# A LoRA feed-forward kernel: ScalarE and VectorE take their work in TensorE's order, the gathers of B wait for x, and row numbers take four operations

## The chip, the core and the metric

One core of a Trainium2 chip runs the whole kernel. The metric is the device time of one execution in microseconds (us). The engines are named as the profile names them: PE (TensorE), DVE (VectorE), ACT (ScalarE), POOL (GpSimd) and SP (SyncE, which here only issues transfers).

## What is computed

Eight sequences of 128 tokens (x is 8 x 128 x 512, float32) go through a gated feed-forward layer in which every sequence has its own low-rank adapter, then through a quantized linear layer, and are added to x:

```python
def lora_add(base, inp, A, B):
    Ab = A[layer_idx][lora_indices]
    Bb = B[layer_idx][lora_indices]
    t = jnp.einsum('bri,bni->bnr', Ab, inp)
    return base + jnp.einsum('bor,bnr->bno', Bb, t) * SCALE
gate = lora_add(jnp.einsum('bnh,fh->bnf', x, W_gate), x, A_gate, B_gate)
up = lora_add(jnp.einsum('bnh,fh->bnf', x, W_up), x, A_up, B_up)
act = jax.nn.silu(gate) * up
down = lora_add(jnp.einsum('bnf,hf->bnh', act, W_down), act, A_down, B_down)
...
w = (weight_q - zero_point) * scale          # per group of 128 inputs
x = x + down @ w.T + bias
```

H is 512, F is 1376, the rank R is 16. The index of an adapter (`itok_B_2_6`, one per sequence) is data, so the rows of A and B are gathered by indirect transfers whose row numbers are worked out on the chip.

## The kernel before, in words

Every float32 product is made from two parts: an operand v is split into `v_hi` (v rounded, by ACT) and `v_lo` (v minus `v_hi`, by DVE), and PE does three products, hi x hi, hi x lo and lo x hi. So each piece of weights, tokens or activations passes ACT, then DVE, then PE.

F is cut into 11 tiles (`FT`) of 128, of which tile 1 (`SHORT`) has 96 real columns; its free 32 columns hold the rows of A, so that the same matmuls that make this tile also make t = A x. The tokens come in 2 halves of 512. A unit u is one tile and one half: units 0 to 3 are (tile 0, half 0), (tile 1, half 0), (tile 0, half 1), (tile 1, half 1), and from unit 4 on tile u // 2 and half u % 2. Each unit has a PSUM bank for gate and one for up.

PE's program is written out by hand: nine warm-up matmuls; `first_units` (tile 0, both halves, while x and its weights come in), with `turn_a` (transposes of the gathered A, `a_nat`, L713) between; `short_unit` (L729) for tile 1, whose last piece of half 0 raises `t_done`; `adapters(0)` and `adapters(1)` (L753, L757), which add B t to the first two units and so need `b_stack` and `t_stack`; the rest of `short_unit` for half 1; `weights(4)` (L744) and `adapters(2)` to `adapters(4)`; then for every unit from 5 on `weights(u)`, `adapters(u)` and projections of finished activations (`project_act`, L768 and L770). After unit 5 stands `pe.wait_ge(act_done, 4)`, which wants the activation of unit 3 before `project_act(0)`. Then follow the down projection (L819, L829) and the last layer (L852).

ACT and DVE have matching lists, made of the same parts:

- `b_part(j)`: ACT makes `b_hi` from the gathered B of tile j (L376), DVE makes `b_stack` (L505). There is one `b_hi`, so the next one waits for the `b_stack` before it. Tiles 0 to 2 (`EARLY` is 3) come with the gathers of `b_early`, tiles 3 to 10 with those of `b_late`.
- `t_part(h)`: DVE masks t out of PSUM (L524), ACT makes three parts of `t_stack` from it (L391, L392), DVE the fourth (L529).
- `w_part(j)`: `w_hi` and `w_lo` of tile j (L370, L498).
- `silu_part`/`up_part` (L399, L540) and `act_part` (L404, L546) of a unit: the activation and its two parts.

After unit 1 the lists alternate in one loop over u: silu, then `b_part(j + 2)` for an even u or `w_part(j + 2)` for an odd one, then `act_part`; at u = 2 that is `b_part(3)`, the first that needs `b_late`.

POOL issues the indirect transfers one after another (L327): `a_nat`, 4 of `b_early` (one per pair of sequences), 8 of `ad_raw` (A of the down projection), 4 of `b_late`, one of `bd_nat`. All need row numbers from DVE (`number_rows`, L567 to L589). SP issues the plain loads (L238 to L247): x in eight pieces with the first tile's weights between, `w_raw` of tile 1, then it waits for `b_early` before tile 2, 3 and 4; tile 5 waits for `w_lo` of tile 2.

Of the kernel before, what the change touches and what calls it, by code (L numbers as in the profile page):

```python
# [32 lines left out]
def adaln_ffn(nc, x, x_t, idx, w_gu, a_gu, b_early, b_late, a_dn, b_dn, w_dn, w_tail, wq, zs, bias, out):  # L33
    x_flat = x.rearrange("b t h -> (b t) h")
    out_flat = out.rearrange("b t h -> (b t) h")
    idx_row = idx.rearrange("(a b) -> a b", a=1)

    with ExitStack() as ctx:
# [50 lines left out]
        idx_all = at("idx_all", "act", [P, NB], I32, small)  # L89
        ids_f = at("ids_f", "act", [P, NB], F32, small + 32)  # L90
        ids = at("ids", "act", [P, NB], U32, small + 64)
        pcol = at("pcol", "act", [P, 1], F32, small + 96)
        rows_f = at("rows_f", "act", [P, PAIRS + 1], F32, small + 128)
        rows = at("rows", "act", [P, PAIRS + 1], U32, small + 160)
        idx_f = at("idx_f", "act", [P, NB], F32, small + 192)
        own = at("own", "act", [P, NB], F32, small + 224)
        picked = at("picked", "act", [P, PAIRS + 1, NB], F32, small + 256)
        sums = at("sums", "act", [P, PAIRS + 1], F32, small + 416)
# [205 lines left out]
        def _(pool):  # L304
# [4 lines left out]
            pool.wait_ge(own_made, 1)  # L309
            nc.gpsimd.affine_select(out=own[:, :], in_=own[:, :], compare_op=ALU.is_ge, fill=0.0, base=0,  # L310
                                    pattern=[[-R, NB]], channel_multiplier=1).then_inc(own_made, 1)
            pool.wait_ge(own_made, 2)
            nc.gpsimd.affine_select(out=own[:, :], in_=own[:, :], compare_op=ALU.is_ge, fill=0.0, base=R - 1,
                                    pattern=[[R, NB]], channel_multiplier=-1).then_inc(own_made, 1)
# [46 lines left out]
        def _(act):  # L361
# [51 lines left out]
            act.dma_start(idx_all[:, :], idx_row.broadcast_to([P, NB])).then_inc(idx_landed, 16)  # L413
# [12 lines left out]
            w_part(2)  # L426
            b_part(0)
            b_part(1)
            t_part(0)

            for u in range(UNITS):
                j = u // 2
                silu_part(u)
                if j + 2 < FT and u != 1:
# [7 lines left out]
                if u == 1:  # L442
                    t_part(1)
# [43 lines left out]
        def _(dve):  # L487
# [76 lines left out]
            def number_rows():  # L564

                dve.wait_ge(idx_landed, 16)
                nc.vector.tensor_copy(idx_f[:, :], idx_all[:, :]).then_inc(picked_made, 1)  # L567
# [6 lines left out]
                for p in range(PAIRS):
                    pair = idx_f[:, 2 * p:2 * p + 2].unsqueeze(1).broadcast_to([P, NB // 2, 2])
                    nc.vector.tensor_tensor(picked[:, p, :].rearrange("p (c e) -> p c e", e=2), pair,
                                            own[:, :].rearrange("p (c e) -> p c e", e=2), ALU.mult
                                            ).then_inc(picked_made, 1)
# [2 lines left out]
                dve.wait_ge(picked_made, PAIRS + 2)
                nc.vector.tensor_reduce(out=sums[:, :], in_=picked[:, :, :], axis=mybir.AxisListType.X, op=ALU.add
                                        ).then_inc(rows_made, 1)
                dve.wait_ge(rows_made, 1)
                dve.wait_ge(ranks_made, 1)
                nc.vector.tensor_tensor(rows_f[:, :], sums[:, :], ranks_t[:, 0:1].broadcast_to([P, PAIRS + 1]), ALU.add
                                        ).then_inc(rows_made, 1)
# [331 lines left out]
```

## Time and profile before

| | us |
|---|---|
| median of three runs | 243.28 (242.06 to 243.92) |
| the profiled execution, its own time | 243.33 |
| its span, from the first to the last instruction | 241.3 |
| PE busy | 232.5 (96% of the span) |
| DVE busy | 101.0 (42%) |
| ACT busy | 79.9 (33%) |
| POOL busy | 47.2 (20%) |

Times in the rows count from the start of the span. PE, ACT, DVE and POOL run in the order of their own programs; an engine's idle time stands in brackets with what released it. A gather's row on POOL is the time in which its transfer is prepared, not that of the data; the time to landing counts from the start of the issue until its semaphore is raised. The granted clock of PE is 1.00 at 2.4 GHz and 0.50 at 1.2 GHz.

### The profile page before, as it was taken

What the parts mean: (1) busy time and instruction counts of PE and PEld (TensorE: products, weight loads), DVE (VectorE), ACT (ScalarE), POOL (GpSimd) and SP (SyncE); (2) the same over time, 40 slices, a digit from 0 to 9 for tenths busy, and PEclk for the clock granted to TensorE, in tenths of its full rate; (3) what the DMA queues carried; (4) which work ended last, traced back from release to release, by engine and by line L of the source; (5) the groups of instructions that cost most, each with busy time, mean ns of one, the idle gap of its engine ahead of it and who ended that gap; (6) DMA issues with size and microseconds to landing.
All of it is one profiled execution on the core that took longest, in us unless ns stands there. A gap on an engine that the chain in (4) does not pass through costs nothing.

```text
span 241.3 us, 2878 instructions
## 1 busy us (share of the span) xinstructions
PE 232.5 (96%) x1130; PEld 197.1 (82%) x1130; DVE 101.0 (42%) x146; ACT 79.9 (33%) x120; POOL 47.2 (20%) x49
## 2 busy tenths in 40 slices
PE   8989679999999999999999999999999999999995
PEld 7769668888888888888888888888888888888885
DVE  3972757695233344644444222167520711103222
ACT  5762374873222223533333222274300500000000
POOL 3677730000000000000000000003992001950000
PEclk9999959999999999999999999999999999999999
DMA  5997899058020203000000000185520003601232
GB/s 180 382 259 259 282 246 227 9 175 277 9 87 0 87 0 119 14 0 0 3 0 0 0 3 0 20 327 217 198 87 0 0 3 107 241 0 44 91 124 92
DMA packets 9164, 25.15 MB, mean 104 GB/s; under 512 B 1344, under 2 KB 2240, under 8 KB 8640
## 3 DMA queue, kind: packets, MB, share of 16 engines
q1 hardware_dynamic: 7408, 18.88, 22.7%
q0 software_dynamic: 1312, 5.83, 9.3%
q10 hardware_dynamic: 432, 0.27, 0.4%
q8 instruction: 9, 0.15, 0.3%
q14 instruction: 3, 0.02, 0.0%
HBM read 22.61 MB, written 2.10 MB: 102 GB/s over the span
## 4 chain that ended last, share of the span: by engine, by line
PE 86%; DMA 5%; ACT 2%; DVE 2%; issue 2%; POOL 2%; ACTq 0%
PE gate_ps L744 19%; PE up_ps L744 19%; PE gate_ps L819 11%; PE up_ps L819 11%; PE gate_ps L852 4%; PE up_ps L852 3%; DMA b_raw<-in_b_early,rows 3%; PE gate_ps L753 2%; PE td_ps L852 2%; PE up_ps L753 2%; PE td_ps L768 2%; PE td_ps L770 2%; PE up_ps L757 2%; PE gate_ps L757 2%; DMA w_raw<-in_w_gu 2%
## 5 line engine op out<-in xcount | busy, mean ns | idle before, releaser
L540 DVE TENSOR_TENSOR actf<-up_ps,silu 128x512 f32<-128x512 f32 (+1 forms) x21 | 14.5, 690 | 64.0 <-ACT silu L399 58.5
L399 ACT ACTIVATE silu<-gate_ps 128x512 f32<-128x512 f32 (+1 forms) x21 | 12.5, 596 | 71.3 <-PE gate_ps L757 71.3
L347 POOL CAST wq_val<-wq_int 128x512 f32<-128x512 int32 x4 | 4.9, 1226 | 134.4 <-DVE wl_lo L659 134.4
L744 PE MATMUL gate_ps<-xt_hi,w_hi 128*128 128x512 f32 x72 | 19.6, 394 | 0.0
L744 PE MATMUL gate_ps<-xt_lo,w_hi 128*128 128x512 f32 x72 | 19.3, 390 | 0.0
L744 PE MATMUL up_ps<-xt_lo,w_hi 128*128 128x512 f32 x72 | 19.3, 390 | 0.0
L744 PE MATMUL up_ps<-xt_hi,w_hi 128*128 128x512 f32 x72 | 19.3, 390 | 0.0
L546 DVE TENSOR_TENSOR act_lo<-actf,act_hi 128x512 fp32r<-128x512 f32 (+1 forms) x22 | 15.0, 684 | 3.4 <-ACT act_hi L404 3.4
L744 PEld LDWEIGHTS gate_ps<-xt_lo,w_hi 128*128 128x128 f32 x72 | 13.5, 188 | 3.0
L744 PEld LDWEIGHTS gate_ps<-xt_hi,w_hi 128*128 128x128 f32 x72 | 13.5, 188 | 3.0
L744 PEld LDWEIGHTS up_ps<-xt_lo,w_hi 128*128 128x128 f32 x72 | 13.5, 188 | 2.8
L744 PEld LDWEIGHTS up_ps<-xt_hi,w_hi 128*128 128x128 f32 x72 | 13.5, 188 | 2.8
L404 ACT CAST act_hi<-actf 128x512 fp32r<-128x512 f32 (+1 forms) x22 | 13.6, 618 | 5.8 <-DVE actf L540 5.6
L505 DVE SCALAR_TENSOR_TENSOR b_stack<-b_hi,lo_rows,b_raw 96x1024 fp32r<-96x1024 f32 x11 | 14.1, 1279 | 2.6 <-ACT b_hi L376 2.6
L744 PE MATMUL up_ps<-xt_hi,w_lo 128*128 128x512 f32 x54 | 15.2, 389 | 0.0
L744 PE MATMUL gate_ps<-xt_hi,w_lo 128*128 128x512 f32 x54 | 15.2, 389 | 0.0
L358 POOL TENSOR_TENSOR res<-res,bias_t 128x512 f32<-128x512 f32 x8 | 10.0, 1290 | 22.1 <-DMA res<-in_x 22.1
L498 DVE TENSOR_TENSOR w_lo<-w_raw,w_hi 128x1024 fp32r<-128x1024 f32 x9 | 11.0, 1222 | 6.3 <-ACT w_hi L370 6.3
L753 PE MATMUL gate_ps<-t_stack,b_stack 96*128 96x256 f32 (+1 forms) x42 | 9.0, 299 | 3.9 <-ACT t_stack L392 3.9
L753 PEld LDWEIGHTS gate_ps<-t_stack,b_stack 96*128 96x128 f32 (+1 forms) x42 | 8.2, 199 | 5.7 <-issue 4.1
L376 ACT CAST b_hi<-b_raw 96x1024 fp32r<-96x1024 f32 x11 | 11.4, 1040 | 1.6 <-DVE b_stack L505 1.6
L744 PEld LDWEIGHTS gate_ps<-xt_hi,w_lo 128*128 128x128 f32 x54 | 10.1, 188 | 2.1
(169 smaller groups left out, 454.1 us busy)
## 6 DMA issues: line engine op xcount, KB each, us to landing
w_raw<-in_w_gu SPq DMA_DIRECT2D x10, 512.0 KB, 3.9
wd_raw<-in_w_dn SPq DMA_DIRECT2D x4, 640.0 KB, 4.9
x_raw<-in_x_t SPq DMA_DIRECT2D x8, 256.0 KB, 5.3
zs_in<-in_zs SPq DMA_DIRECT2D x4, 512.0 KB, 5.2
res<-in_x SPq DMA_DIRECT2D x8, 256.0 KB, 4.4
out_y<-res SPq DMA_DIRECT2D x7, 256.0 KB, 2.1
wq_int<-in_wq SPq DMA_DIRECT2D x1, 1024.0 KB, 5.5
wl_raw<-in_w_tail SPq DMA_DIRECT2D x4, 192.0 KB, 4.3
```

The costliest lines, as they stand in the source:

```text
L358: nc.gpsimd.tensor_tensor(res[:, n, :], res[:, n, :], bias_t[:, :], ALU.add).then_inc(biased, 1)
L376: nc.scalar.copy(b_hi[0:KL, :, :], b_raw[0:KL, :, j, :]).then_inc(b_hied, 1)
L399: nc.scalar.activation(silu[0:m, u % 2, :], unit_ps[u][0][0:m, :], ACT.Silu).then_inc(silu_done, 1)
L404: nc.scalar.copy(toks(act_hi, j, h)[0:m], by_pair(actf[0:m, u % 2, :])).then_inc(act_hied, 1)
L498: nc.vector.tensor_tensor(w_lo[:, w_slot(j), :, :, :], w_raw[:, j % 3, :, :, :], w_hi[:, w_slot(j), :, :, :].bitcast(F32), SUB).then_inc(w ...
L505: nc.vector.scalar_tensor_tensor(out=b_stack[0:KL, :, j, :], in0=b_hi[0:KL, :, :].bitcast(F32), scalar=lo_rows[0:KL, 0:1], in1=b_raw[0:KL, ...
L540: nc.vector.tensor_tensor(actf[0:m, u % 2, :], unit_ps[u][1][0:m, :], silu[0:m, u % 2, :], ALU.mult).then_inc(act_done, 1)
L546: nc.vector.tensor_tensor(toks(act_lo, j, h)[0:m], by_pair(actf[0:m, u % 2, :]), toks(act_hi, j, h)[0:m].bitcast(F32), SUB).then_inc(act_l ...
L744: mm(ps[:, :], w[:, w_slot(j), k, g, :], v[:, k, cols_of(h)], start=n + k == 0, stop=False)
L753: last = mm(ps[0:m, p * PT:(p + 1) * PT], b_stack[0:KL, 2 * h + p, j, g * P:g * P + m], t_stack[0:KL, g, h * HALF + p * PT:h * HALF + (p + ...
L819: mm(ps[:, :], w[s][:, i, :], toks(v, LONG[i], h), start=n + i == 0, stop=False)
L852: last = mm(ps[:, cols], v[:, t, n * P:(n + 1) * P], w[:, t, cols], start=c == 0, stop=c == 3 * KT - 1)
```

## The change

Three things change; PE's program is the same.

1. ACT and DVE. `w_part(2)` stands behind `b_part(0)`, `b_part(1)` and `t_part(0)`, and the first two units' activations are written out by hand, with `t_part(1)` ahead of `b_part(2)`. From unit 2 on the loop is as it was.
2. POOL. The gathers of `b_early` wait for the last piece of x (`x_landed[7]`). Every gather behind them in POOL's program is behind that wait too. The two preparations of `own` are gone.
3. Row numbers. The host lays the indices out per partition (13 numbers each), so that DVE needs one multiply-add and one conversion for `rows`, and the same for `ids`: 4 operations in place of 11.

```diff
             act.dma_start(w_raw[:, 0, 0, :, :], w_gu[0][:, 0]).then_inc(first_landed[0], 16)
-            act.dma_start(idx_all[:, :], idx_row.broadcast_to([P, NB])).then_inc(idx_landed, 16)
+            act.dma_start(idx_all[:, :], idx).then_inc(idx_landed, 16)
...
-            pool.wait_ge(rows_made, 3)
+            pool.wait_ge(rows_made, 2)
             gather(a_nat[:, :, :].rearrange("p c m -> p (c m)"), a_gu, rows[:, PAIRS:PAIRS + 1], a_landed)
+            pool.wait_ge(x_landed[2 * KT - 1], 16)
             for p in range(PAIRS):
                 gather(b_raw[0:KL, p, 0:EARLY, :].rearrange("p j m -> p (j m)"), b_early, rows[0:KL, p:p + 1],
                        b_landed[0])
...
@@ ACT
-            w_part(2)
             b_part(0)
             b_part(1)
             t_part(0)
-
-            for u in range(UNITS):
+            w_part(2)
+            silu_part(0)
+            silu_part(1)
+            act_part(0)
+            act_part(1)
+            t_part(1)
+            b_part(2)
+
+            for u in range(2, UNITS):
...
@@ DVE, number_rows
-                nc.vector.tensor_copy(idx_f[:, :], idx_all[:, :]).then_inc(picked_made, 1)
...
+                dve.wait_ge(ranks_made, 1)
+                nc.vector.scalar_tensor_tensor(out=rows_f[:, :], in0=idx_all[:, 0:PAIRS + 1], scalar=float(R),
+                                               in1=ranks_t[:, 0:1].broadcast_to([P, PAIRS + 1]), op0=ALU.mult,
+                                               op1=ALU.add).then_inc(rows_made, 1)
...
+                dve.wait_ge(rows_made, 1)
+                nc.vector.tensor_copy(rows[:, :], rows_f[:, :]).then_inc(rows_made, 1)
...
@@ DVE
-            w_part(2)
             b_part(0)
-            b_part(1)
             dve.wait_ge(mask_made, 4)
             t_part(0)
-
-            for u in range(UNITS):
+            b_part(1)
+            up_part(0)
+            w_part(2)
+            up_part(1)
+            t_part(1)
+            b_part(2)
+            act_part(0)
+            act_part(1)
+
+            for u in range(2, UNITS):
```

ACT's instructions behind the four of A (L385), before: `w_hi` of tile 2, two of B, then t of half 0 (`t_val_61`), and later t of half 1 (`t_val_62`).

```order
L370 CAST w_hi<-w_raw 128x1024 [waits w_landed2]
L376 CAST b_hi<-b_raw 96x1024 [waits b_early_landed]
L376 CAST b_hi<-b_raw 96x1024 [waits b_stacked,b_early_landed]
L391 CAST t_stack<-t_val_61 32x512 [waits t_masked] x2
L392 CAST t_stack<-t_val_61 32x2x512
L399 ACTIVATE silu<-gate_ps 128x512 [waits gate_done]
L376 CAST b_hi<-b_raw 96x1024 [waits b_stacked,b_early_landed]
L404 CAST act_hi<-actf 128x2x256 [waits act_done]
L399 ACTIVATE silu<-gate_ps 96x512 [waits gate_done]
L404 CAST act_hi<-actf 96x2x256 [waits act_done]
L391 CAST t_stack<-t_val_62 32x512 [waits t_masked] x2
L392 CAST t_stack<-t_val_62 32x2x512
```

The same place in the changed kernel (its line numbers are lower by 11):

```order
L365 CAST b_hi<-b_raw 96x1024 [waits b_early_landed]
L365 CAST b_hi<-b_raw 96x1024 [waits b_stacked,b_early_landed]
L380 CAST t_stack<-t_val_61 32x512 [waits t_masked] x2
L381 CAST t_stack<-t_val_61 32x2x512
L359 CAST w_hi<-w_raw 128x1024 [waits w_landed2]
L388 ACTIVATE silu<-gate_ps 128x512 [waits gate_done]
L388 ACTIVATE silu<-gate_ps 96x512 [waits gate_done]
L393 CAST act_hi<-actf 128x2x256 [waits act_done]
L393 CAST act_hi<-actf 96x2x256 [waits act_done]
L380 CAST t_stack<-t_val_62 32x512 [waits t_masked] x2
L381 CAST t_stack<-t_val_62 32x2x512
L365 CAST b_hi<-b_raw 96x1024 [waits b_stacked,b_early_landed]
```

`w_hi` of tile 2 moved behind t of half 0, and B of tile 2 (the last `b_hi` here) behind t of half 1. The next two on ACT are in both kernels silu of unit 2 and `b_part(3)`.

DVE's instructions behind the four of A (L517), before:

```order
L498 TENSOR_TENSOR w_lo<-w_raw,w_hi 128x1024 [waits w_hied]
L505 SCALAR_TENSOR_TENSOR b_stack<-b_hi,lo_rows,b_raw 96x4x256 [waits lo_rows_set,b_hied]
L505 SCALAR_TENSOR_TENSOR b_stack<-b_hi,lo_rows,b_raw 96x4x256 [waits b_hied]
L524 TENSOR_TENSOR t_val_61<-gate_ps,mask_t 32x512 [waits t_done,mask_made]
L524 TENSOR_TENSOR t_val_61<-up_ps,mask_t 32x512
L529 TENSOR_TENSOR t_stack<-t_val_61,t_stack 32x512 [waits t_hied] x2
L540 TENSOR_TENSOR actf<-up_ps,silu 128x512 [waits unit_done,silu_done]
```

And in the changed kernel:

```order
L498 SCALAR_TENSOR_TENSOR b_stack<-b_hi,lo_rows,b_raw 96x4x256 [waits lo_rows_set,b_hied]
L517 TENSOR_TENSOR t_val_61<-gate_ps,mask_t 32x512 [waits t_done,mask_made]
L517 TENSOR_TENSOR t_val_61<-up_ps,mask_t 32x512
L522 TENSOR_TENSOR t_stack<-t_val_61,t_stack 32x512 [waits t_hied] x2
L498 SCALAR_TENSOR_TENSOR b_stack<-b_hi,lo_rows,b_raw 96x4x256 [waits b_hied]
L533 TENSOR_TENSOR actf<-up_ps,silu 128x512 [waits unit_done,silu_done]
L491 TENSOR_TENSOR w_lo<-w_raw,w_hi 128x1024 [waits w_hied]
L533 TENSOR_TENSOR actf<-up_ps,silu 96x512 [waits unit_done,silu_done]
```

`w_lo` of tile 2 moved from the head to behind the first activation, and t of half 0 ahead of the second `b_stack`.

POOL's transfers in the changed kernel, behind its preparations:

```order
L315 DMA a_nat<-in_a_gu,rows 128x1024 [waits rows_made]
L315 DMA b_raw<-in_b_early,rows 96x768 [waits x_landed7]
L315 DMA b_raw<-in_b_early,rows 96x768 x3
L315 DMA ad_raw<-in_a_dn,ids 128x176 [waits ids_made]
L315 DMA ad_raw<-in_a_dn,ids 128x176 x7
L315 DMA b_raw<-in_b_late,rows 96x2048 x4
L315 DMA bd_nat<-in_b_dn,rows 128x512
```

The order of the gathers is that of before; the wait for `x_landed7` is new, and 16 more transfers stand behind the one that waits.

## Rows read from the trace of the kernel before

**Rows 1.** The page, busy time of each engine.

```profile
PE 232.5 (96%) x1130; PEld 197.1 (82%) x1130; DVE 101.0 (42%) x146; ACT 79.9 (33%) x120; POOL 47.2 (20%) x49
```

**Rows 2.** Chain of waits, 12 to 56 us: start, us, what.

```profile
12.92 6.20 DMA b_raw<-in_b_early,rows
...
19.14 3.65 DMA w_raw<-in_w_gu
...
25.04 1.29 DVE b_stack L505
...
28.80 0.70 DVE t_val L524
```

**Rows 3.** Timeline of PE: start, us, line, operation, out<-in, idle before.

```profile
15.05 1.06 PE L713 MATMUL td_ps<-ident,a_nat 128*128 128x128 f32 x8 [1.16 <-DMA a_nat<-in_a_gu,rows]
...
26.88 1.12 PE L729 MATMUL td_ps<-xt_hi,sh_hi 128*128 128x256 f32 x8
...
37.54 1.09 PE L744 MATMUL gate_ps<-xt_hi,w_hi 128*128 128x512 f32 x4
...
50.87 0.39 PE L768 MATMUL td_ps<-act_hi,ad_st 128*128 128x512 f32 x1
```

**Rows 4.** Stretches: us, busy of PE, PEld, DVE, ACT, POOL, PEclk, DMA share, GB/s.

```profile
28.00:31.93 3.93, 0.01 (x1) 0.04 (x1) 3.37 (x5) 2.27 (x3) 3.01 (x4) 0.76 1.00 264
31.93:37.54 5.61, 5.61 (x27) 5.36 (x27) 3.12 (x4) 2.94 (x5) 0.38 (x1) 0.56 1.00 241
42.55:43.97 1.42, 1.42 (x12) 1.30 (x10) 0.00 (x0) 0.74 (x2) 0.00 (x0) 1.00 0.06 12
```

**Rows 5.** Timeline of DVE, the first and last operation of the row numbers.

```profile
5.69 0.17 DVE L567 CAST idx_f<-idx_all 128x8 f32<-128x8 int32 x1
...
6.83 0.17 DVE L589 CAST rows<-rows_f 128x5 uint32<-128x5 f32 x1
```

**Rows 6.** Timeline of SP and POOL, the issues.

```profile
5.49 0.43 SPq L238 DMA_DIRECT2D x_raw<-in_x_t  x1
...
25.15 0.33 SPq L244 DMA_DIRECT2D w_raw<-in_w_gu  x1
...
7.30 1.33 POOL L327 DMA_INDIRECT a_nat<-in_a_gu,rows  x1 [4.05 <-DVE rows L589]
8.94 0.94 POOL L327 DMA_INDIRECT b_raw<-in_b_early,rows  x1 [0.31 <-issue]
...
15.40 1.77 POOL L327 DMA_INDIRECT ad_raw<-in_a_dn,ids  x1 [0.30 <-issue]
...
24.15 1.78 POOL L327 DMA_INDIRECT ad_raw<-in_a_dn,ids  x1 [0.30 <-issue]
26.24 0.91 POOL L327 DMA_INDIRECT b_raw<-in_b_late,rows  x1 [0.30 <-issue]
27.46 0.92 POOL L327 DMA_INDIRECT b_raw<-in_b_late,rows  x1 [0.30 <-issue]
...
29.89 0.90 POOL L327 DMA_INDIRECT b_raw<-in_b_late,rows  x1 [0.31 <-issue]
```

**Rows 7.** Time to landing (last number, us) of transfers issued at 5.49, 26.24, 29.89.

```profile
x_raw<-in_x_t SPq DMA_DIRECT2D x1, 256.0 KB, 5.9
...
b_raw<-in_b_late,rows POOLq DMA_INDIRECT x1, 6.8
...
b_raw<-in_b_late,rows POOLq DMA_INDIRECT x1, 12.7
```

**Rows 8.** Timeline of ACT and DVE, from tile 3's B to unit 3's activation.

```profile
43.72 1.04 ACT L376 CAST b_hi<-b_raw 96x1024 fp32r<-96x1024 f32 x1
...
48.20 0.68 DVE L540 TENSOR_TENSOR actf<-td_ps,silu 96x512 f32<-96x512 f32 x1
```

**Rows 9.** Timeline of DVE, two operations beside gathers that POOL prepares.

```profile
23.89 1.22 DVE L498 TENSOR_TENSOR w_lo<-w_raw,w_hi 128x1024 fp32r<-128x1024 f32 x1 [4.54 <-ACT w_hi L370]
...
27.49 1.28 DVE L505 SCALAR_TENSOR_TENSOR b_stack<-b_hi,lo_rows,b_raw 96x1024 fp32r<-96x1024 f32 x1 [1.18 <-ACT b_hi L376]
```

More of the change, by code:

```diff
@@ L35, in adaln_ffn @@
     out_flat = out.rearrange("b t h -> (b t) h")
-    idx_row = idx.rearrange("(a b) -> a b", a=1)
     with ExitStack() as ctx:
@@ L88, in adaln_ffn @@
         small = late + 2048
[L89 to L98, printed above, removed]
+        idx_all = at("idx_all", "act", [P, PAIRS + 1 + NB], I32, small)
+        ids_f = at("ids_f", "act", [P, NB], F32, small + 64)
+        ids = at("ids", "act", [P, NB], U32, small + 96)
+        pcol = at("pcol", "act", [P, 1], F32, small + 128)
+        rows_f = at("rows_f", "act", [P, PAIRS + 1], F32, small + 160)
+        rows = at("rows", "act", [P, PAIRS + 1], U32, small + 192)
         ranks = at("ranks", "act", [P, Q], F32, small + 448)
@@ L308, in _ @@
                            allow_small_or_imprecise_dtypes=True).then_inc(cols_made, 1)
[L309 to L314, printed above, removed]
             pool.wait_ge(mask_made, 1)
@@ L429, in _ @@
             t_part(0)
-            for u in range(UNITS):
+            w_part(2)
[6 more added lines that the diff above has]
+            for u in range(2, UNITS):
                 j = u // 2
                 silu_part(u)
-                if j + 2 < FT and u != 1:
+                if j + 2 < FT:
                     if u % 2 == 0:
@@ L441, in _ @@
                 act_part(u)
-                if u == 1:
-                    t_part(1)
                 if u == 2:
@@ L569, in number_rows @@
+                nc.vector.scalar_tensor_tensor(out=ids_f[:, :], in0=idx_all[:, PAIRS + 1:], scalar=float(P),
                                                in1=pcol[:, 0:1].broadcast_to([P, NB]), op0=ALU.mult, op1=ALU.add
                                                ).then_inc(ids_made, 1)
-                dve.wait_ge(picked_made, 1)
-                dve.wait_ge(own_made, 3)
-                nc.vector.tensor_tensor(picked[:, PAIRS, :], idx_f[:, :], own[:, :], ALU.mult).then_inc(picked_made, 1)
@@ L574, in number_rows @@
[L574 to L578, printed above, removed]
+                dve.wait_ge(rows_made, 1)
+                nc.vector.tensor_copy(rows[:, :], rows_f[:, :]).then_inc(rows_made, 1)
@@ L579, in number_rows @@
                 dve.wait_ge(ids_made, 1)
                 nc.vector.tensor_copy(ids[:, :], ids_f[:, :]).then_inc(ids_made, 1)
[L581 to L587, printed above, removed]
@@ L588, in number_rows @@
-                dve.wait_ge(rows_made, 2)
-                nc.vector.tensor_copy(rows[:, :], rows_f[:, :]).then_inc(rows_made, 1)
             for k in range(KT):
@@ L605, in _ @@
                 a_part(i)
-            w_part(2)
             b_part(0)
-            b_part(1)
             dve.wait_ge(mask_made, 4)
             t_part(0)
-            for u in range(UNITS):
+            b_part(1)
[7 more added lines that the diff above has]
+            for u in range(2, UNITS):
                 j = u // 2
                 up_part(u)
-                if j + 2 < FT and u != 1:
+                if j + 2 < FT:
                     if u % 2 == 0:
@@ L624, in _ @@
                 act_part(u)
-                if u == 1:
-                    t_part(1)
                 if u == 2:
@@ L892 @@
     zs = _np.stack([_np.asarray(inputs[n]).T for n in ('L0_ffn_zero_point', 'L0_ffn_scale')], axis=1)
+    idx = _np.asarray(inputs['itok_B_2_6'])
+    idx_all = _np.concatenate([_np.tile(_np.repeat(idx.reshape(PAIRS, 2).T, R, axis=0), (P // Q, 1)),
+                               _np.repeat(idx, R)[:, None], _np.tile(idx, (P, 1))], axis=1)
     laid = {
@@ L895 @@
         'x_t': x.reshape(2, HALF, KT, P).transpose(0, 2, 3, 1),
-        'idx': inputs['itok_B_2_6'],
+        'idx': idx_all,
         'w_gu': w_gu,
```

3 lines of the change are left out of this document (removed).

## The prediction, made before the changed kernel had run

> **What bounds the kernel now.** I read the page first: PE is busy for 232.5 of 241.3 us [rows 1], so nothing but PE's gaps and slow stretches can be won. The chain of waits shows where they are: from 31.93 on all of it is PE's. Before that it runs from the gather of `b_early` over the load of tile 2's weights and ACT and DVE to `t_stack` [rows 2]. PE's timeline and the table of stretches give three pieces:
>
> - 1.16 us before the transposes of A at 15.05, waiting for `a_nat` [rows 3].
> - 3.93 us from 28.00 to 31.93: PE has done its last piece of `short_unit` (begun at 26.88) and waits for `adapters(0)` [rows 3, 4].
> - The slow clock that follows. The mean granted clock is 0.76 in that wait and 0.56 in the 5.61 us after it, in which PE never rests: nearly all of it at 1.2 GHz [rows 4]. These 5.61 us hold `adapters(0)` and `adapters(1)` and 16 matmuls of `short_unit`. At the full clock the like pair (`adapters(2)`, `adapters(3)`) takes 1.42 us [rows 4], and 8 matmuls of `short_unit` follow each other in 0.96 (28.00 less 26.88 is 1.12 with the last one's tail, which counts once), so the same work is 1.42 + 1.92 = 3.34. The slow clock costs 5.61 - 3.34 = 2.27, say 2.3 us.
>
> Together 7.4 us: this is all that stands in front of PE up to 50.87, where `project_act(0)` begins [rows 3].
>
> **The change part by part.**
>
> Row numbers. The chain of small operations runs from 5.69 to 7.00 [rows 5], 11 of them; four, of which one pair depends on each other, end at about 6.1 by the same spacing. POOL's `a_nat` goes out 0.9 us earlier than 7.30 [rows 6], and DVE is free 0.8 us sooner. With no `b_early` traffic beside it `a_nat` should land more than the 1.16 us earlier that PE wants. Between 0 and 1.16 us are won, and I take 1.1.
>
> The order of ACT and DVE. `t_part(0)` began at 28.80 and PE started behind it at 31.93, 3.13 us [rows 2, 4]. It came late because DVE did `w_lo`, `b_stack`, `b_stack` first, and those waited for tile 2's weights, which SP asks for only when `b_early` has landed (19.14, 3.65 us to come) [rows 2]. Now t waits only for `b_stack` 0 and for PE's own `t_done`, some 3.9 us (four groups of 8) before PE's last `short_unit` piece ends; 3.1 fits into 3.9. The early gathers may land at 21 us instead of 19.12 without disturbing this, since ACT and DVE need 2.3 us for B of tile 0, and `t_done` comes at about 23. So the 3.93 wait is gone, and without it the 2.3 of slow clock too. `w_part(2)` now lies beside `adapters(0)`, `adapters(1)` and 16 matmuls (3.3 us); `w_lo` (1.22) [rows 9] is wanted 1.9 us after `weights(4)` begins and has about 2 us to spare. `t_part(1)` and `b_part(2)` (3.1 + 2.3) start with the second `t_done`, lie beside `weights(4)` (37.54 to 42.55, 5.0) and the two `adapters` behind it (1.42) [rows 3, 4], and just fit.
>
> By these parts alone PE would be at `project_act(0)` at 50.87 - 1.1 - 3.9 - 2.3 = 43.6.
>
> The wait for x. This is the part that I expect to decide. The last piece of x is issued at 5.49 and lands 5.9 later, at 11.4 [rows 6, 7]. `b_early` 0 went out at 8.94 [rows 6]; now it goes at 11.5, 2.55 later. Behind it POOL has 3 more of `b_early`, 8 of `ad_raw`, 4 of `b_late` and `bd_nat`, one after another, so `b_late` 0 moves from 26.24 to 28.8. The last of `b_late` was issued at 29.89 and landed 12.7 later, at 42.6; the first took 6.8 and landed at 33.0 [rows 6, 7]. The four landings lie (42.6 - 33.0) / 3 = 3.2 us apart, far more than the 1.2 between two issues: the 16 DMA engines are full (share 1.00 in both stretches) [rows 4]. The queue of transfers ahead of `b_late` runs dry earlier than POOL comes to it. So the landing moves with the first issue: 42.6 + 2.55 = 45.15. Tile 5's weights, asked for at 25.15 before [rows 6], are now asked for when `w_lo` of tile 2 is done, near 30, and share the engines with `b_late` as before. A little less is left over from tile 4, so I take 45.0.
>
> Who waits for it: ACT's `b_part(3)`, and behind it on ACT the high parts of unit 2 and of `ad_st`, silu of unit 3 and `w_part(3)`. Before, it ran at 43.72, 1.1 us after the landing, and hid it wholly; unit 3's activation, which releases `project_act(0)`, ended at 48.20 + 0.68 = 48.88, 5.16 later [rows 8], with PE arriving only at 50.87. Now ACT is there at about 36.5 (PE at 43.6, less a `weights` of 5.0 and some 2 us of `adapters`) and stands until 45.0. Unit 3's activation ends at 45.0 + 5.2 = 50.2. PE, ready at 43.6, waits 6.6 us for it. Everything won in front is swallowed: PE is at `project_act(0)` at 50.2 instead of 50.87, 0.7 us earlier.
>
> The clock again. A wait of 3.93 us brought PE to 1.2 GHz and cost 2.3 [rows 4]. A wait of 6.6 does the same: + 2.3, now at the start of `weights(6)`, where there is also nothing but PE to hide it.
>
> The Trainium skill, "TensorE: Matmul & The Clock Gate", Part 1, says that an idle PE falls back to half its clock and returns only after a stretch of steady work; the stretches show both levels here, and by that rule the price comes once for a long wait, not per microsecond. The sum goes by the 2.3 of the rows.
>
> **Sum:** -1.1 - 3.9 - 2.3 + 6.6 + 2.3 = +1.6. The profiled execution took 243.33, its span 241.3; so the span becomes 242.9 and the time 244.9. The median of the runs before is 243.28, the same within 0.05; 244.9 is 0.7% above it.
>
> **The unknown, bounded.** It is one number, the landing L of the last `b_late`: the time is 243.33 + (L + 5.2 - 50.87) + 2.3 = L + 200.0 (rounded) as long as PE waits long. L = 43.3 makes it equal to before. From below: two of the gathers between took 1.77 and 1.78 where an undisturbed one takes 0.91 to 0.94 [rows 6]. If neither is long, L is 45.0 - 1.7 = 43.3. From above, if as much again is added, 46.7.
>
> What makes them long: the gather of 24.15 lies on the `w_lo` of 23.89 (both inputs in SBUF), but the one of 27.46, 0.92 long, lies just as fully on the `b_stack` of 27.49 [rows 6, 9]. In the new order `w_lo` of tile 2 falls upon the first of `b_late`, so what it took from an `ad_raw` it may take from that one; the sum leaves that out. The Trainium skill, "SBUF — State Buffer", "Who interferes with whom", says that a DVE instruction with two SBUF inputs keeps a POOL instruction that reads SBUF waiting until it is done. By that rule the gather at 27.46 should have been long too and was not, so I give it little weight; with it one more gather would be 0.8 us longer and the time 245.7.
>
> **The rivals.**
>
> A. `b_late` is in time: PE's gain of 7.3 stands, 236.0. It needs L at or under 38.4. For it speaks only that less is queued on the DMA engines when POOL comes to `b_late`; against it stand the 3.2 us between landings, which alone put the last one 9.6 behind the first. Chance 0.08.
>
> B. POOL is quicker than before, since DVE's long subtractions fall elsewhere: L = 43.3, PE is released at 48.5 and has waited 4.9, time 243.3. A wait that short still loses the clock (3.93 did). Chance 0.13. If here the clock held, it would be 241.0, at the edge of 1% faster; with a still earlier landing it is beyond, a fifth of this case.
>
> C. The gathers become longer instead, beside the `sh_lo` subtractions that now lie on `b_early` and the `w_lo` on `b_late`: with two more that are 0.8 longer L is 46.7 and the time 246.7. From L = 45.7 on it is over 1% slower. Chance 0.13.
>
> D. The change does nothing in front, because `b_early` now lands after 22 and `b_stack` holds t back. Then PE waits in front as before, arrives late at `project_act(0)` and waits less there; the end is still set by L: 244.9 or, with two losses of clock, up to 247.2. Chance 0.04.
>
> **How the numbers follow.** My forecast has the chance 0.62: the case in which `b_late` sets PE's restart and the clock is lost once, by itself 243.3 to 246.0. The range 241.0 to 247.0 takes in B and most of C and D, and leaves out A and the far ends of C and D, about 0.14. What a measurement of this kernel can tell from no change is about 1%, that is 240.8 to 245.7. Over 1% faster: A and a fifth of B, 0.11. Over 1% slower: C, half of D and a sixth of the forecast, 0.25. Within 1%: 0.64.
>
> **What the profile of the changed kernel would show.** PE has no wait of a microsecond between 14 and 42. `adapters(0)` starts near 27, at clock 1.00. POOL's first `b_early` starts at 11.4 to 11.6, its first `b_late` near 28.8. ACT's `b_hi` after silu of unit 2 stands idle for some 8 us, released by the DMA of `b_late` near 45. PE has one wait of 6 to 7 us before L768's `project_act(0)`, released by DVE's `actf` of unit 3, and clock 0.50 for some 5 us behind it. If `b_late` lands before 41 the prediction is wrong to the fast side, and if the clock is whole behind that wait it is wrong by 2.3.

## The result, and the profile after

| | before | changed |
|---|---|---|
| median of four runs, us | 243.55 (242.06 to 243.92) | 246.73 (245.85 to 248.91) |
| profiled execution, us | 243.33 | 247.55 |
| its span, us | 241.3 | 245.4 |
| PE's mean granted clock | 0.986 | 0.979 |

The ratio is 1.0162, with a 95% interval of 1.0087 to 1.0236: 1.6% slower (the two medians alone give 1.3%). A later call gave 1.0131 (1.0097 to 1.0164) for the same kernel. Ratios, here and below, leave out runs that took over 1.5% longer than the fastest of the same kernel. The forecast was 244.9, 0.7% slower; the direction and the place are as forecast, the size is about twice that.

PE's timeline of the changed kernel, at the places of [rows 3]:

```profile
13.68 1.04 PE L697 MATMUL td_ps<-ident,a_nat 128*128 128x128 f32 x8
...
26.46 0.40 PE L737 MATMUL gate_ps<-t_stack,b_stack 96*128 96x256 f32 x2
...
52.23 0.80 PE L752 MATMUL td_ps<-act_hi,ad_st 128*128 128x512 f32 x1 [8.95 <-DVE actf L533]
...
54.10 1.91 PE L728 MATMUL gate_ps<-xt_hi,w_hi 128*128 128x512 f32 x4
...
60.85 0.40 PE L737 MATMUL gate_ps<-t_stack,b_stack 96*128 96x256 f32 x2
```

Both waits in front are gone: the transposes begin at 13.68 and `adapters(0)` at 26.46, without brackets. PE is ready for `project_act(0)` at 52.23 - 8.95 = 43.28; in the kernel before it was there at 50.87. Then it waits 8.95 us and is slow: a group of four matmuls that takes 1.09 elsewhere takes 1.91.

What ACT and DVE did meanwhile, at the places of [rows 8]:

```profile
35.47 0.60 ACT L388 ACTIVATE silu<-gate_ps 128x512 f32<-128x512 f32 x1 [1.15 <-PE gate_ps L741]
47.01 1.04 ACT L365 CAST b_hi<-b_raw 96x1024 fp32r<-96x1024 f32 x1 [10.95 <-DMA b_raw<-in_b_late,rows]
...
51.50 0.68 DVE L533 TENSOR_TENSOR actf<-td_ps,silu 96x512 f32<-96x512 f32 x1
```

ACT stands for 10.95 us at `b_part(3)`. From its start to the end of unit 3's activation it is 52.18 - 47.01 = 5.17 us; before it was 5.16.

POOL's and SP's issues, at the places of [rows 6], and the time to landing of the load issued at 29.61 and of the last gather of `b_late`:

```profile
6.35 1.41 POOL L315 DMA_INDIRECT a_nat<-in_a_gu,rows  x1 [3.11 <-DVE rows L567]
10.52 0.99 POOL L315 DMA_INDIRECT b_raw<-in_b_early,rows  x1 [2.76 <-DMA x_raw<-in_x_t]
...
28.00 0.92 POOL L315 DMA_INDIRECT b_raw<-in_b_late,rows  x1 [0.30 <-issue]
...
31.89 1.17 POOL L315 DMA_INDIRECT b_raw<-in_b_late,rows  x1 [0.30 <-issue]
...
29.61 0.33 SPq L238 DMA_DIRECT2D w_raw<-in_w_gu  x1
...
w_raw<-in_w_gu SPq DMA_DIRECT2D x1, 512.0 KB, 11.3
...
b_raw<-in_b_late,rows POOLq DMA_INDIRECT x1, 15.1
```

The first `b_late` goes out at 28.00 and the last lands at 31.89 + 15.1 = 47.0. The load of tile 5's weights, in the midst of the gathers, takes 11.3 us; in the kernel before, asked for at 25.15, it took about 4:

```profile
w_raw<-in_w_gu SPq DMA_DIRECT2D x1, 512.0 KB, 4.1
```

The stretches show DMA engines with nothing to do just ahead (27 to 28), and the clock at half behind the wait (columns as in [rows 4]):

```profile
27.00:28.00 1.00, 1.00 (x10) 0.93 (x8) 0.24 (x1) 0.76 (x2) 0.69 (x2) 1.00 0.00 0
...
48.00:50.00 2.00, 0.00 (x0) 0.00 (x0) 1.91 (x3) 2.00 (x5) 0.00 (x0) 0.50 0.00 0
50.00:52.00 2.00, 0.00 (x0) 0.00 (x0) 2.00 (x3) 1.36 (x2) 0.00 (x0) 0.50 0.01 4
```

The books: PE's restart is 52.23 instead of 50.87, 1.36 later; from there to `adapters(6)` it takes 60.85 - 52.23 = 8.62 instead of 5.94 (50.87 to 56.81), 2.68 more for the clock. Together 4.0 of the 4.1 us by which the span grew. `adapters(6)` in the kernel before:

```profile
56.81 0.40 PE L753 MATMUL gate_ps<-t_stack,b_stack 96*128 96x256 f32 x2
```

What stands behind `adapters(6)` took 186.5 to 186.7 us in this profile, in that of the kernel before and in those of e1, e3, e4, e5, e8, e9, e10, a2 and v2 below, so what they differ by lies in front of it.

### The profile page after: what moved, and what is told of

It reads as the page before. It is cut to its first block, busy times and chain, and to the rows that moved or that the text cites. A ratio compares the mean times of both kernels' runs of the same rounds, so it can differ in the third digit from the quotient of the medians.

```text
span 245.4 us, 2867 instructions
## 1 busy us (share of the span) xinstructions
PE 232.7 (95%) x1130; PEld 197.1 (80%) x1130; DVE 100.1 (41%) x138; ACT 80.0 (33%) x120; POOL 47.4 (19%) x47
## 2 busy tenths in 40 slices
DMA packets 9164, 25.15 MB, mean 103 GB/s; under 512 B 1344, under 2 KB 2240, under 8 KB 8640
## 3 DMA queue, kind: packets, MB, share of 16 engines
q1 hardware_dynamic: 7408, 18.88, 22.0%
## 4 chain that ended last, share of the span: by engine, by line
PE 78%; DMA 8%; POOL 7%; issue 2%; SPq 2%; DVE 2%; ACT 0%; DVEq 0%
PE gate_ps L728 17%; PE up_ps L728 16%; PE gate_ps L803 11%; PE up_ps L803 11%; DMA b_raw<-in_b_late,rows 6%; POOL ad_raw L315 4%; PE gate_ps L836 4%; POOL b_raw L315 3%; PE up_ps L836 3%; PE td_ps L752 2%; PE td_ps L754 2%; PE td_ps L836 2%; DMA x_raw<-in_x_t 2%; PE gate_ps L737 2%; PE up_ps L737 2%
## 5 line engine op out<-in xcount | busy, mean ns | idle before, releaser
L728 PE MATMUL gate_ps<-xt_hi,w_hi 128*128 128x512 f32 x72 | 20.4, 406 | 0.0
L728 PE MATMUL gate_ps<-xt_lo,w_hi 128*128 128x512 f32 x72 | 20.1, 402 | 0.0
L728 PE MATMUL up_ps<-xt_lo,w_hi 128*128 128x512 f32 x72 | 19.2, 389 | 0.0
L752 PE MATMUL td_ps<-act_hi,ad_st 128*128 128x512 f32 (+1 forms) x22 | 9.3, 422 | 8.9 <-DVE actf L533 8.9
L728 PEld LDWEIGHTS gate_ps<-xt_lo,w_hi 128*128 128x128 f32 x72 | 14.1, 196 | 3.2
L728 PEld LDWEIGHTS gate_ps<-xt_hi,w_hi 128*128 128x128 f32 x72 | 14.0, 196 | 3.2
L752 PEld LDWEIGHTS td_ps<-act_hi,ad_st 128*128 128x128 f32 (+1 forms) x22 | 4.4, 202 | 9.5 <-DVE actf L533 9.3
L728 PEld LDWEIGHTS up_ps<-xt_hi,w_lo 128*128 128x128 f32 x54 | 10.1, 188 | 2.1
```

Source lines behind the costliest of these rows:

```text
L728: mm(ps[:, :], w[:, w_slot(j), k, g, :], v[:, k, cols_of(h)], start=n + k == 0, stop=False)
L752: mm(td_ps[h][:, :], w, toks(act_hi, j, h)[0:m], start=j == 0, stop=False, skip_group_check=True)
```

## The experiments

In what follows L is the landing of the last `b_late`, and every ratio is to the kernel before, run on the same chip in the same call.

### Is it the gathers, and which part of the change holds them back?

`e1_no_x_wait`:

```diff
-            pool.wait_ge(x_landed[2 * KT - 1], 16)
```

> The changed kernel with POOL's wait for x taken out; nothing else. Theory (the landing L of the last b_late sets PE's restart; in the changed kernel's profile L is 47.0 and the execution 247.55, so time is L + 200.5): POOL starts b_early near 8.1 instead of 10.5, so b_late 0 goes out near 25.6 instead of 28.0 and L falls by the same 2.4 to 44.6; PE still waits some 6.5 us in front of project_act(0) and still loses its clock; time 245.1, about 1.6 to 2.4 under the changed kernel and 1.5 above the one before. Rival 1 (the new order of ACT and DVE is itself what loses, whatever the gathers do): no change, 246.7. Rival 2 (the wait for x is the whole loss, and without it the gain in front stands): PE's wait is gone and the time is 236 to 238.

Measured: ratio 1.0059 (1.0022 to 1.0095).

```profile
25.61 1.38 POOL L315 DMA_INDIRECT b_raw<-in_b_late,rows  x1 [0.30 <-issue]
...
43.88 1.04 ACT L364 CAST b_hi<-b_raw 96x1024 fp32r<-96x1024 f32 x1 [7.19 <-DMA b_raw<-in_b_late,rows]
...
49.10 0.79 PE L751 MATMUL td_ps<-act_hi,ad_st 128*128 128x512 f32 x1 [5.20 <-DVE actf L532]
```

`b_late` goes out 2.4 earlier, and PE's restart is again 5.2 behind ACT's `b_part(3)`. L fell by 3.1 rather than 2.4. The wait for x is about half of the loss; without it the rest of the change still gives no gain.

`e5_before_x_wait`, the kernel before with that one line added:

```diff
+            pool.wait_ge(x_landed[2 * KT - 1], 16)
```

> The kernel before with one line of the change: POOL's gathers of b_early wait for the last piece of x. Nothing else. Theory: b_late 0 goes out 1.6 to 2.5 later than 26.24, the last lands near 45, and project_act(0), which begins at 50.87 in the kernel before, has 2 us in hand: PE's restart is L + 5.2 = 50.2, so nothing is lost behind, a little is won or lost in front (a_nat sooner, b_early as late): 0 to 1 us around the kernel before, ratio 0.998 to 1.004. The loss of the whole change then comes from the wait and the new order together: the order moves PE's need for b_late 7 us forward, and the new wait behind it costs a second loss of clock. Rival (the wait for x alone costs what the whole change costs): 3 us slower, ratio 1.012 or more.

Measured: ratio 1.0058 (1.0036 to 1.0080), a little more than I expected.

```profile
31.84 0.77 PE L754 MATMUL gate_ps<-t_stack,b_stack 96*128 96x256 f32 x2 [4.91 <-ACT t_stack L393]
...
44.35 1.04 ACT L377 CAST b_hi<-b_raw 96x1024 fp32r<-96x1024 f32 x1
```

`b_part(3)` does not wait at all (no bracket), so behind nothing is lost, as expected. In front `a_nat` is in time and PE reaches its wait a microsecond earlier, but `t_stack` comes no sooner (31.84 against 31.93): the wait is 4.91 instead of 3.93, and in this execution the clock came back only near 38. `project_act(0)` begins at 51.50 instead of 50.87, and these 0.63 us are the whole difference between the two profiled executions.

`e9_rows_only`, the row numbers in four operations alone (ACT, DVE and POOL in the order of before, no wait for x):

```diff
+                nc.vector.scalar_tensor_tensor(out=rows_f[:, :], in0=idx_all[:, 0:PAIRS + 1], scalar=float(R),
...
-                nc.vector.tensor_reduce(out=sums[:, :], in_=picked[:, :, :], axis=mybir.AxisListType.X, op=ALU.add
```

> Only the third part of the change: row numbers in four operations, indices laid out per partition; ACT, DVE and POOL in the order of before, no wait for x. Theory: a_nat and all gathers go out 0.9 sooner, t_stack and with it PE's start come 0 to 0.9 sooner, and so the kernel gains 0 to 1 us: ratio 0.996 to 1.000. Rival: none of it reaches the path, 1.000.

Measured: ratio 0.9937 (0.9907 to 0.9968), a gain, and more than I had thought.

```profile
29.62 0.76 PE L728 MATMUL gate_ps<-t_stack,b_stack 96*128 96x256 f32 x2 [3.50 <-ACT t_stack L380]
...
49.28 0.39 PE L743 MATMUL td_ps<-act_hi,ad_st 128*128 128x512 f32 x1
```

The gathers begin 0.9 to 1.1 sooner and tile 2's weights are there at 20.50 instead of 22.8, so `adapters(0)` starts 2.3 sooner and `project_act(0)` 1.6 sooner. Why the weights gain more than the gathers do was not taken apart.

So the parts are: row numbers 0.6% faster; the wait for x 0.6% slower alone and 0.7 to 1.0% slower on top of the rest; the new order of ACT and DVE, which the run without the wait adds to the row numbers, 1.0059 / 0.9937 = 1.2% slower. These are differences of ratios from separate calls, each with an interval of 0.2 to 0.4% to either side. The order does what it was written for and loses, because it brings PE 7 us sooner to data that come no sooner, where it then stands long enough to lose its clock. The two profiles show it: `project_act(0)` begins at 49.28 in e9 and at 49.10 in e1, so that next to nothing is left of the gain in front, and e1 then takes 7.63 us to `adapters(6)` where e9 takes 5.94.

### What is in the transit of b_late?

`e3_w5_held`:

```diff
             for j in range(5, FT):
                 sp.wait_ge(w_loed, w_count(j - 3))
+                if j == 5:
+                    sp.wait_ge(b_landed[1], PAIRS * 16)
                 load_w(j)
```

> The changed kernel, but SP asks for tile 5's weights only when b_late has landed (they are wanted after 64). It takes away the transfer that in the changed kernel was issued at 29.6, in the middle of b_late, and took 11.3 us. Theory (the part of L that I had not counted, 47.0 instead of 45.0, is these weights sharing the engines with b_late, where before they had landed at 29.3): L falls by 1.5 to 2, to 45 to 45.5, and the time to 244.9 to 245.9. Rival (the late part of b_late is slow on some of the DMA engines by itself): L stays within 0.5 of 47.0 and the time within 0.6 of the changed kernel.

Measured: ratio 1.0094 (1.0055 to 1.0133).

```profile
28.20 0.91 POOL L317 DMA_INDIRECT b_raw<-in_b_late,rows  x1 [0.30 <-issue]
...
b_raw<-in_b_late,rows POOLq DMA_INDIRECT x1, 12.1
...
49.31 0.80 PE L754 MATMUL td_ps<-act_hi,ad_st 128*128 128x512 f32 x1 [5.91 <-DVE actf L535]
```

The first gather goes out at 28.20, as in the changed kernel, and the last lands 12.1 after its issue instead of 15.1, at 44.1. PE's wait falls from 8.95 to 5.91. One load of half a megabyte among the gathers costs them near 3 us between these two profiles, more than the 1.5 to 2 that I had expected.

`e8_no_x_w5_held` has both edits, of e1 and of e3.

> The changed kernel without POOL's wait for x and with tile 5's weights asked for only when b_late has landed. Theory: both effects on L add: 43.9 (without the wait) less 2 to 3 for the weights, 41 to 42; PE's wait in front of project_act(0) is 3 to 4 us, the clock is still lost; ratio to before 0.993 to 0.999. Rival (the two hide each other, L is bound by the DMA engines' load from 20 us on): L stays at 43.5 or more, ratio 1.004 or more.

Measured: ratio 0.9942 (0.9906 to 0.9978), but from half of the runs. The ten fall into two groups, five from 239.61 to 242.96, of which the ratio is made, and five from 243.55 to 244.56. The median of all ten is 243.25 beside 242.81 for the kernel before. The profiled execution, 243.55, is one of the slower group:

```profile
42.96 1.04 ACT L366 CAST b_hi<-b_raw 96x1024 fp32r<-96x1024 f32 x1 [7.05 <-DMA b_raw<-in_b_late,rows]
...
48.18 0.79 PE L753 MATMUL td_ps<-act_hi,ad_st 128*128 128x512 f32 x1 [5.06 <-DVE actf L534]
```

L is 42.9, between the 41 to 42 of the theory and the 43.5 of its rival, and PE waits 5.06 where I had 3 to 4. Here the held load is worth only 0.9 us beside e1. That the two effects add in full is not shown.

`a2_changed_again` is the changed kernel once more.

> The changed kernel once more, to stand beside the others on the same chip and to show how L and the time go together from execution to execution: L 45 to 47, ratio to before 1.009 to 1.02, and the execution at L plus 200 to 201.

Measured: 1.0131 (1.0097 to 1.0164).

```profile
29.37 0.91 POOL L315 DMA_INDIRECT b_raw<-in_b_late,rows  x1 [0.30 <-issue]
...
46.80 1.04 ACT L365 CAST b_hi<-b_raw 96x1024 fp32r<-96x1024 f32 x1 [11.02 <-DMA b_raw<-in_b_late,rows]
...
52.02 0.80 PE L752 MATMUL td_ps<-act_hi,ad_st 128*128 128x512 f32 x1 [9.02 <-DVE actf L533]
```

The execution took 246.45, L being 46.8. The first gather is 1.4 later than in the first profile and the last lands at nearly the same time. Tile 5's weights, asked for at 29.40 beside the first gather, took 4.2 us this time, not 11.3. From the first issue to the last landing it takes 19.0 and 17.4 us in the two profiles of the changed kernel and 18.3 in e1, where tile 5's weights lie among the gathers, but 15.9 in e3 and 16.4 in e8, where they are held back, and 16.4 in the kernel before, where they had landed at 29.3.

### Is the slow clock a cost of its own?

`e4_pe_filled`:

```diff
+                    pe.wait_ge(act_done, 3)
+                    for _ in range(36):
+                        mm(gate_ps[2][:, :], xt_hi[:, 0, 0:P], xt_hi[:, 0, 0:HALF], start=True, stop=True)
                     pe.wait_ge(act_done, 4)
```

> The changed kernel with 36 matmuls of 512 columns, whose result is thrown away, put into PE's wait ahead of project_act(0): about 8.4 us of work in a wait of 8.95. Nothing that the output needs is left out. Theory (behind the wait PE runs at 1.2 GHz for some 5.4 us and loses 2.7): the clock stays 1.00 behind the wait, and the time is 2.3 to 2.7 under the changed kernel, near 244.2, while L and PE's restart stay. Rival (the loss behind the wait is not the clock but ACT and DVE catching up): no change of time.

Measured: ratio 1.0073 (1.0036 to 1.0109), clock 1.00 throughout; this execution took 244.16.

```profile
51.52 0.50 PE L752 MATMUL td_ps<-act_hi,ad_st 128*128 128x512 f32 x1 [0.47 <-DVE actf L533]
```

PE's restart is 0.71 sooner than in the changed kernel's profile, and from it to `adapters(6)` PE takes 6.04 us instead of 8.62. So 2.58 of the 3.39 by which this execution is shorter are the clock, and matmuls whose result nobody reads brought them back. The Trainium skill, "TensorE: Matmul & The Clock Gate", Part 1, says that the clock is set by how busy PE has been recently. The rows agree.

The price is not a constant. Against 5.94 at the full clock the same stretch took 8.62 behind a wait of 8.95, but 7.83 behind 9.02 (a2), 7.63 behind 5.20 (e1), 8.18 behind 5.91 (e3) and 8.76 behind 5.06 (e8): 1.7 to 2.8 us for the clock, and not more behind the longer waits.

### Can the gain in front be kept?

`e2_late_first` moves the four gathers of `b_late` ahead of the eight of `ad_raw`:

```diff
+            for p in range(PAIRS):
+                gather(b_raw[0:KL, p, EARLY:FT, :].rearrange("p j m -> p (j m)"), b_late, rows[0:KL, p:p + 1],
+                       b_landed[1])
             pool.wait_ge(ids_made, 2)
```

> The changed kernel with POOL's four gathers of b_late moved ahead of the eight of ad_raw; the wait for x stays. Theory: b_late 0 goes out near 16 instead of 28.0 and L is near 36, before ACT comes to it at 36 to 37; ad_raw, issued from 21 to 31 instead, is in time for ACT's cast behind b_part(3). PE's wait of 8.95 us and the slow clock behind it (2.7) go, so the time is 247.5 - 9.0 - 2.7 = 236, with up to 2 us lost where tile 2's weights share the DMA engines with b_late and come late for weights(4): 236 to 238. Rival (the DMA engines' load, not POOL's order, holds b_late back): L moves by less than 4 us, PE still waits 5 us or more, 243 or above.

Measured: median 242.57 beside 242.50 for the kernel before, from 4 runs (240.37, 241.15, 244.00, 244.34; no interval, so no verdict on the time): in no run the time that the theory gave, and in the profile not the wait that its rival gave. The profile is that of 241.15.

```profile
30.04 1.04 ACT L359 CAST w_hi<-w_raw 128x1024 fp32r<-128x1024 f32 x1 [4.79 <-DMA w_raw<-in_w_gu]
...
32.36 2.08 PE L728 MATMUL gate_ps<-xt_hi,w_hi 128*128 128x512 f32 x4 [3.08 <-DVE actf L533]
...
41.40 1.04 ACT L365 CAST b_hi<-b_raw 96x1024 fp32r<-96x1024 f32 x1
```

`b_part(3)` no longer waits, so POOL's order did hold `b_late` back. Its first gather goes out at 15.99 and its last lands at 37.7. But tile 2's weights, asked for at 18.44 when `b_late` had begun, reach ACT at 30.04 instead of before 25.9, and the first activations stand behind them in ACT's program. PE waits 3.08 us at `weights(4)` instead, and loses its clock there.

`v1_interleaved` gives POOL the order a_nat, two of `ad_raw`, (wait for x) `b_early`, three of `ad_raw`, `b_late`, three of `ad_raw`, `bd_nat`, and holds two loads. SP works in the order of its program, so tile 5's load, which stands behind them, is held with them:

```diff
             load_w(2)
+            sp.wait_ge(b_landed[1], PAIRS * 16)
             sp.wait_ge(w_loed, w_count(0))
             load_w(3)
```

> The changed kernel with its 16 gathers in another order and two loads held back: on POOL two of ad_raw go into the wait for x, then come b_early, three more of ad_raw, b_late, the last three of ad_raw; SP asks for the weights of tiles 3 and 4 only when b_late has landed, so that tile 2's weights are alone on the DMA engines when b_early has come in. Theory (with b_late at hand when ACT comes to it, near 37, and no load of SP among the gathers, the gain in front stands): b_late 0 is issued near 20 and the last has landed by 37; PE has no wait over 1 us before 60 and keeps its clock; the time is the changed kernel's less 8.95 and 2.7, 235 to 237, ratio to before 0.965 to 0.975. Rival (POOL or the DMA engines can't bring b_late in so early, or tile 2's weights come late again as in the run with b_late first, where they took 11.3 us): PE waits 3 us or more somewhere and the time is 239 or above.

Measured: ratio 0.9720 (0.9690 to 0.9750), 236.5 us.

```profile
21.67 1.75 POOL L316 DMA_INDIRECT b_raw<-in_b_late,rows  x1 [0.30 <-issue]
...
38.52 1.05 ACT L370 CAST b_hi<-b_raw 96x1024 fp32r<-96x1024 f32 x1 [2.60 <-DMA b_raw<-in_b_late,rows]
...
43.75 0.50 PE L757 MATMUL td_ps<-act_hi,ad_st 128*128 128x512 f32 x1 [0.61 <-DVE actf L538]
```

L is 38.5, 1.5 later than I had expected, PE waits 0.61, and the clock stays 1.00. One of the six runs took 240.55.

`v2_loads_not_held` is the same with the loads where they were:

```diff
-            sp.wait_ge(b_landed[1], PAIRS * 16)
```

> The interleaved kernel (two gathers of ad_raw in the wait for x, b_early, three of ad_raw, b_late, three of ad_raw), but SP asks for the weights of tiles 3 and 4 right behind tile 2's, as in the changed kernel. Theory (a plain load that lies among the gathers of b_late costs b_late 1.5 to 2 us, as tile 5's weights did): the two loads add 3 to 3.5 to the landing of 38.45, L is 41.5 to 42, PE waits 3 to 4 us in front of project_act(0) and loses some of its clock; ratio to before 0.982 to 0.995. Rival (the order of the gathers alone did it): ratio 0.970 to 0.975, no wait.

Measured: ratio 1.0031 (0.9997 to 1.0065).

```profile
19.79 10.23 SPq L238 DMA_DIRECT2D w_raw<-in_w_gu  x4
...
44.04 1.04 ACT L369 CAST b_hi<-b_raw 96x1024 fp32r<-96x1024 f32 x1 [7.89 <-DMA b_raw<-in_b_late,rows]
...
49.26 0.79 PE L756 MATMUL td_ps<-act_hi,ad_st 128*128 128x512 f32 x1 [5.90 <-DVE actf L537]
```

L goes from 38.5 to 44.0, where I had expected 3 to 3.5 more. But it is three loads that lie in the transit here, not two: those of tiles 3 and 4 go out right behind tile 2's at 19.79, just ahead of the first `b_late` at 21.33, and tile 5's at 29.70, which v1 had held with them. From first issue to last landing it takes 22.7 us instead of 16.8, 5.9 more or 2.0 for each load. The order of the gathers alone does not give the gain; the loads have to be out of their way too. What holding the three loads would do with the changed kernel's own order was not run.

`v3_no_x_wait` is v1 without the wait for x:

> The interleaved kernel without the wait for x: a_nat, b_early, three of ad_raw, b_late, five of ad_raw; tiles 3 and 4 held back as there. It prices the wait for x where b_late does not bind. Theory: b_early begins at 8.2 instead of 11.1 but competes with x and a_nat, so PE waits 1.0 for a_nat as in the run without the wait; b_late comes earlier by 2 and is needed no sooner. Ratio 0.973 to 0.978 against 0.972: the wait for x is worth 0.5 to 1 us once the gathers behind it are in time. Rival (the wait for x is worth nothing anywhere): 0.972 or less.

Measured: ratio 0.9705 (0.9659 to 0.9750), 235.6 us, the lowest median, though its interval overlaps that of v1. PE has no wait of note from 12 to 60, not even for `a_nat`; in e1, with the same gathers up to there, that wait was 1.01. My theory that the wait for x is worth something once the rest is in time finds no support.

### What makes a gather on POOL long?

`e10_dve_pairs` adds four operations with both inputs in SBUF on DVE, where it stood idle:

```diff
+            for k in range(4):
+                if k:
+                    dve.wait_ge(dummy_done, k)
+                nc.vector.tensor_tensor(bias_t[:, :], x_raw[:, 1, k, :], xt_hi[:, k, HALF:NT].bitcast(F32), SUB
+                                        ).then_inc(dummy_done, 1)
```

> The changed kernel with four operations added on DVE behind the parts of A, near 17.8 to 20.9, where it stands idle: subtractions of 128x512 with both inputs in SBUF, into a place that is overwritten later. It is a look at POOL's gathers, not at the time. In the profiles so far every long gather fits one rule: it starts while such an operation runs on DVE and ends 0.82 us after that operation's end; with one input in PSUM (t_val, L517) the gather beside it stays at 0.95. Theory: the gathers of ad_raw that start between 17.8 and 20.9 last up to 0.69 longer, each ending 0.8 after an end of one of the added operations. Rival (the long ones come from the DMA rings or the place in the queue): the gathers there stay at 0.95 as in the changed kernel.

Measured, DVE and then POOL:

```profile
17.83 2.85 DVE L590 TENSOR_TENSOR bias_t<-x_raw,xt_hi 128x512 f32<-128x512 f32 x4
...
17.71 0.95 POOL L316 DMA_INDIRECT ad_raw<-in_a_dn,ids  x1 [0.30 <-issue]
18.98 1.08 POOL L316 DMA_INDIRECT ad_raw<-in_a_dn,ids  x1 [0.31 <-issue]
20.36 1.15 POOL L316 DMA_INDIRECT ad_raw<-in_a_dn,ids  x1 [0.30 <-issue]
```

The four take 0.72 each with their spacing, so they end near 18.5, 19.2, 20.0 and 20.7. The gather of 17.71 had begun before the first and took 0.95. That of 18.98 ended at 20.06 and that of 20.36 at 21.51, each 0.8 behind an end. In the changed kernel the one of 18.88 took 0.95. This kernel ran once (247.43 us), for a look at the gathers and not at the time.

## Why the prediction was right and wrong

**Right, by its steps.** The waits in front and their slow clock fall away: PE was ready at 43.28 where I had 43.6. The wait moves to `project_act(0)`, released by unit 3's activation, 5.17 us behind `b_part(3)` where I had 5.16, with ACT standing at `b_late`. The clock is lost there a second time (e4 shows it as a cost of its own). With that the sum needed L and the price of the clock.

**The step that failed** is the landing L of the last `b_late`: "Tile 5's weights ... share the engines with `b_late` as before", hence 45.0. It measured 47.0. The first of `b_late` went out at 28.0 rather than 28.8 (x had landed at 10.2, not 11.4), so the transit was 3 us longer than my 16.2, not shorter. In the kernel before these weights were asked for at 25.15 and had landed at 29.3, for the most part ahead of the gathers; now they lay in their midst. The run that holds them back lands its last `b_late` 2.9 sooner. The mechanism was right, the term was mis-sized by the one load that I had moved in words and not in the sum. The other profiles with the same place for that load have L at 46.8 (a2) and 46.3 (e4), also above 45.0. Of the 2.6 us by which the profiled execution missed 244.9, 2.0 are L and 0.4 the clock (2.7 where I had 2.3), and 0.2 are left over. That the clock term came so near is in part luck, since it lay anywhere from 1.7 to 2.8 in the profiles.

An estimate says how large the term should have been: from 34 to 44 the changed kernel's stretches show 217 to 274 GB/s, and at that rate 512 KB take about 2.2 us. That would have put L at 47.2.

**Row numbers.** I gave them no gain but the 1.1 us of `a_nat`. Alone they make the kernel 0.6% faster; in its profile tile 2's weights come 2.3 sooner.

**The long gathers.** I gave the rule of the Trainium skill ("SBUF — State Buffer", "Who interferes with whom") little weight, because the gather of 27.46 was short beside a `b_stack` with two inputs in SBUF. That was a misreading of [rows 6, 9]: the gather began 0.03 us before the operation. The same section says that whoever issues first has the shared pair of ports for the whole instruction and the other is blocked. For a gather that comes second the rows agree: 24.15 with 1.78 began 0.26 behind the `w_lo` of 23.89, and ends 0.82 behind its end at 25.11. In the changed kernel it fits too: the gather of 20.13 beside the `b_stack` of 19.78.

```profile
20.13 1.75 POOL L315 DMA_INDIRECT ad_raw<-in_a_dn,ids  x1 [0.30 <-issue]
...
19.78 1.28 DVE L498 SCALAR_TENSOR_TENSOR b_stack<-b_hi,lo_rows,b_raw 96x1024 fp32r<-96x1024 f32 x1 [1.96 <-ACT b_hi L365]
```

(21.06 + 0.82 = 21.88 = 20.13 + 1.75.) For a DVE operation that comes second they do not: the `b_stack` of 27.49 took its usual 1.28. The cost of the long gathers was also read a little low: beside the two of 1.77 and 1.78 a third, at 17.48, took 1.36. The rule would have moved my sum by less than a microsecond either way: the first `b_late` went out between 27.7 and 29.4 in the five profiles with the same order of gathers and the wait for x, and 28.8 lies among them.

**The rivals.** A (gain kept) needed L at or under 38.4; v1 reached 38.5 only with another order of gathers and loads held back, and gave 236.5, where I had written 236.0 for it. C (later `b_late`, over 1% slower) is what happened in size, with 0.13, though by the shared engines and not by longer gathers: from the first of `b_early` to the first of `b_late` POOL took 17.48 us where it had taken 17.30.

**Left open:** why a load of 0.5 MB costs the gathers anything from 0.7 to 3 us from one execution to the other (transits of 17.1 to 19.0 with it, 15.9 and 16.4 where it is held back), and why the executions of e8 fall into two groups. How the DMA engines share their time between the two queues was not taken apart.

## What to carry to other kernels

Before an engine is freed of a wait, follow it to the next thing that it will ask for, and read when that arrives: this reordering won 7.6 us on PE and met a gather that had left POOL's queue too late for it. A queue of gathers is a schedule of its own; put them in the order in which they are needed, and keep plain loads that nobody waits for yet out of their transit. A stall that is moved instead of removed can cost its slow clock again.

## What the runs showed of the hardware

- A plain load of 512 KB took about 4 us ahead of the gathers of `b_late`, 4.2 when it was issued beside the first of them (a2) and 11.3 when it was issued among them. It lengthened their transit by 0.7 to 3 us; three such loads by 5.9.
- The preparation of a gather of `b_late` or `ad_raw` on POOL took 0.90 to 0.96 us undisturbed. Where it began while a DVE operation with both inputs in SBUF ran, it ended 0.8 us after that operation's end (1.75, 1.78, 1.08, 1.15); where it began first, it was not lengthened (0.92, 0.95), and the operation beside it was not either (1.28, as without).
- Waits of 5.1 to 9.0 us cost PE 1.7 to 2.8 us of slow clock behind them, with no order by length, and one of 3.93 cost 2.3; 36 matmuls whose result is thrown away, put into the wait, kept the clock at 1.00.
